# LoRA merge: one fp32r product over 48 stacked rows in place of native products over 16, and six staging slots in place of eight

## The chip, the cores and the metric

The kernel runs on one core of one Trainium2 chip. The metric is the device time of one execution in microseconds (us). The medians of a few executions are compared; executions of one kernel agree within a few tenths of a per cent.

## The reference, cut to what matters

Two macaron blocks: half a feed-forward layer, an attention layer, half a feed-forward layer, each behind a layer norm and added to x. The feed-forward layers have 1376 hidden channels. Those of the second block carry LoRA factors of rank 16 on each of their three weights (gate, up, down).

```python
x = L0_attn_inputs                      # 8 sequences x 256 tokens x 512
x = x + 0.5 * _L0_ffn_ref(_layernorm(x), ...)
x = x + _L0_attn_ref(_layernorm(x), ...)
x = x + 0.5 * _L0_ffn_ref(_layernorm(x), ...)
x = x + 0.5 * _L1_ffn_ref(_layernorm(x), ...)
x = x + _L1_attn_ref(_layernorm(x), ...)
x = x + 0.5 * _L1_ffn_ref(_layernorm(x), ...)

def _matmul_lora(x, w, a, b, scale=1.0):          # every product of _L1_ffn_ref
    out = jnp.einsum('bsd,hd->bsh', x, w)
    out = out + jnp.einsum('bsr,hr->bsh', jnp.einsum('bsd,rd->bsr', x, a), b) * scale
    return out
```

The change touches only how the second block's weights are put together: for gate and up, W[hidden, model] + b a, with b 1376 x 16 and a 16 x 512; for down, W[model, hidden] + b a, with b 512 x 16 and a 16 x 1376.

## The kernel before, in words

**Phases.** `program` (line 1739) runs five phases: f0 (first feed-forward), a0 (first attention), f01 (the last half layer of block 0 and the first of block 1), a1, f1. All activations stay in SBUF. Weights come by DMA through two stage buffers and are split on GpSimd into a high part and a low rest of type fp32r; each product is then three fp32r matmuls (high x high, low x high, high x low; `PASSES`), all of them with 256 or 512 moving columns. A matmul on operands of plain float32 is called native here.

**The LoRA merge.** During a0 the kernel computes the merged weights W + b a of the second block and writes them to HBM, from where f01 and f1 load them like any weight. There are 33 tiles of 128 x 512 (`MERGE_TILES`, line 1634): gate, up, down of m = 0, then of m = 1, and so on to m = 10. For each tile `merge_traffic` (line 1670, on SP's queue) loads the raw tile into one of `MERGE_SLOTS` slots; `MergeTensor.product` (line 1707) makes b a in a PSUM bank; `merge_vector` (line 1728) adds it to the slot; SP stores the slot to HBM. A store waits for the merge of its tile. Behind it SP waits for the store half a ring earlier and issues the load that takes that slot. A gate or up product (line 1722) is four matmuls with 128 columns of a as weights and 128 columns of b as moving operand; a down product (line 1719) is one matmul with 512 moving columns. The factors are native, 16 rows each, gate's at partition 0, up's at 32, down's at 64 (`FACTOR_ROWS`), loaded by six DMAs after f0's last product.

**Order of the work.** The order of a0 is written out by hand: on every engine a function `step(i, c)` gives its work for sequence i and unit c, with c from 0 to 3. Steps start at (-2,3); the work of sequence 0 begins with three convolutions in steps (-1,0) and (-1,1) (`convolve`, 36 matmuls each, line 687), then query/key products (6 matmuls each), scores, values, transposes, and an output projection per sequence. `MERGES` (line 649) says how many merge products go to each step and to which of its three places:

```python
MERGES = {(-1, 0): (0, 2, 2), (-1, 1): (1, 0, 2), (-1, 2): (1, 0, 2), (-1, 3): (1, 0, 2), (0, 0): (1, 1, 2),
          (0, 1): (1, 0, 1), (0, 2): (0, 0, 1), (0, 3): (1, 0, 1), (1, 0): (1, 0, 1), (1, 1): (1, 0, 1),
          (1, 2): (0, 0, 1), (1, 3): (1, 0, 1), (2, 0): (1, 0, 1), (2, 1): (1, 0, 1)}
```

The first place lies between the two query/key products of a step, the second behind the convolution or token transposes, the third at the step's end. TensorE and VectorE use the same table. In place 3, products that use bank 7 first wait until the bank's last content is out.

**Waits.** Each product waits until the PSUM bank's former product has been merged. `merge_bank` (line 662) lets the products alternate between banks 6 and 4 up to step (0,0), use bank 6 in step (0,1) and bank 7 from then on. If the product just before used the same bank, the wait is for that one's merge. `settle` (before convolutions, token transposes and the like) waits until all products issued so far have been merged. ScalarE and VectorE take their work strictly in the order of their own `step`: on ScalarE the high part or output of a convolution, the query and key outputs, exponentials; on VectorE the low rests, masks, maxima, sums, and the merges.

**Memory.** Slots 0 to 3 lie in space that f0 no longer needs, 4 to 7 and the factors in f0's hidden tiles (`M.spare`, `M.factors_at`).

**Start.** SP issues x, then three constants (ident, mask, parity), then the scales (`ffn_scales`, the last is ad) and the first weights. VectorE's first work waits for the constants, for x and for ad.

## Time and profile before

| | us |
|---|---|
| median of three executions | 2325.54 |
| lowest and highest | 2324.9, 2327.5 |
| the profiled execution | 2326.58 |
| span of its trace | 2324.6 |

The span runs from the first instruction to the last; the execution's time has some 2 us around it. Engines in the profile: PE is TensorE's matmuls, PEld its weight loads (beside PE), DVE is VectorE, ACT ScalarE, POOL GpSimd, SP the queue that issues DMAs. In rows of the timeline the first number is the start, the second the duration; durations of matmuls overlap, since they are pipelined, so the cost of one in a stream is the distance between starts. A bracket names the idle time ahead of an instruction and what ended it.

### The profile page before, as it was taken

Reading aid. Unit: us, or ns where it says so; the run is one execution under the profiler, and the core shown is the slowest. Engines: PE = TensorE matmul, PEld = TensorE weight load, DVE = VectorE, ACT = ScalarE, POOL = GpSimd, SP = SyncE. Lnnn points to the kernel's source line nnn. Section 1 sums busy time; section 2 is a strip of 40 time slices with the busy share of each in tenths; the row PEclk is TensorE's granted clock in tenths of the full one; section 3 lists DMA queues with packets and bytes.
Section 4 is the critical chain, followed back from the end, with each engine's and each line's share of the span. In section 5 each row is a group of like instructions: output and inputs, shape, how many; then the busy total and the mean of one; then the engine's idle time right before and its main releaser. Section 6 shows DMA issues by size and latency. Waiting matters only on the chain.

```text
span 2324.6 us, 35994 instructions
## 1 busy us (share of the span) xinstructions
PE 2244.0 (97%) x13942; PEld 1857.7 (80%) x13942; DVE 1016.7 (44%) x2530; ACT 717.0 (31%) x1548; POOL 768.2 (33%) x670
## 2 busy tenths in 40 slices
PE   6999999999999899999999999989999998999999
PEld 5888887887888688888888888878878786888887
DVE  2233243565656523323322223377777775232221
ACT  1112111344445312211111111156666663112111
POOL 5500042233434760002710002357666667600000
PEclk9999999999999999999999999999999999999999
DMA  5200022421000230001300000100000002200000
GB/s 162 74 0 0 0 55 75 137 73 49 1 0 1 60 88 1 1 0 28 99 25 0 0 0 23 50 2 2 2 3 2 2 2 61 77 19 18 0 19 18
DMA packets 39717, 71.24 MB, mean 31 GB/s; under 512 B 5248, under 2 KB 7040, under 8 KB 39584
## 3 DMA queue, kind: packets, MB, share of 16 engines
q1 hardware_dynamic: 38000, 66.28, 9.6%
q10 hardware_dynamic: 1584, 3.15, 0.4%
q8 instruction: 89, 1.46, 0.3%
q14 instruction: 44, 0.36, 0.1%
HBM read 56.76 MB, written 12.65 MB: 30 GB/s over the span
## 4 chain that ended last, share of the span: by engine, by line
PE 86%; DVE 7%; issue 3%; ACT 2%; POOL 1%; DMA 0%; DVEq 0%; SPq 0%; POOLq 0%; ACTq 0%
PE ps L227 41%; PE ps L244 20%; PE ps L687 7%; PE ps L1290 4%; PE ps L1328 3%; PE ps L1313 2%; PE ps L1299 2%; PE ps L1344 2%; PE ps L212 1%; DVE sb_a_p L1548 1%; PE ps L1361 1%; PE ps L1722 1%; DVE sb_a_sums L1004 1%; PE ps L765 1%; POOL sb_a_p L621 1%
## 5 line engine op out<-in xcount | busy, mean ns | idle before, releaser
L227 PE MATMUL ps<-sb_ffn_xT_hi,sb_ffn_gate_hi 128*128 128x512 f32 (+1 forms) x704 | 275.6, 392 | 2.8 <-DVE sb_ffn_xT_lo L348 2.8
L244 PE MATMUL ps<-sb_ffn_down_hi,sb_ffn_hT_hi 128*128 128x512 f32 (+1 forms) x704 | 276.6, 393 | 0.0
L227 PE MATMUL ps<-sb_ffn_xT_lo,sb_ffn_gate_hi 128*128 128x512 f32 (+1 forms) x704 | 275.0, 391 | 0.0
L227 PE MATMUL ps<-sb_ffn_xT_hi,sb_ffn_gate_lo 128*128 128x512 f32 (+1 forms) x704 | 274.8, 390 | 0.0
L244 PE MATMUL ps<-sb_ffn_down_hi,sb_ffn_hT_lo 128*128 128x512 f32 (+1 forms) x704 | 274.3, 390 | 0.0
L227 PE MATMUL ps<-sb_ffn_xT_hi,sb_ffn_up_lo 128*128 128x512 f32 (+1 forms) x704 | 274.2, 389 | 0.0
L227 PE MATMUL ps<-sb_ffn_xT_lo,sb_ffn_up_hi 128*128 128x512 f32 (+1 forms) x704 | 274.2, 389 | 0.0
L244 PE MATMUL ps<-sb_ffn_down_lo,sb_ffn_hT_hi 128*128 128x512 f32 (+1 forms) x704 | 274.1, 389 | 0.0
L227 PE MATMUL ps<-sb_ffn_xT_hi,sb_ffn_up_hi 128*128 128x512 f32 (+1 forms) x704 | 274.0, 389 | 0.0
L302 ACT ACTIVATE sb_ffn_hT_hi<-sb_ffn_act 128x512 fp32r<-128x512 f32 (+1 forms) x176 | 111.2, 632 | 523.1 <-DVE sb_ffn_act L361 523.1
L361 DVE SCALAR_TENSOR_TENSOR sb_ffn_act<-ps,sb_ffn_act 128x512 f32<-128x512 f32 (+1 forms) x88 | 60.8, 691 | 430.8 <-PE ps L227 430.8
L361 DVE SCALAR_TENSOR_TENSOR sb_ffn_act<-ps,sb_ffn_au,sb_ffn_act 128x512 f32<-128x512 f32 (+1 forms) x88 | 66.0, 750 | 392.8 <-PE ps L227 391.3
L162 POOL TENSOR_SCALAR sb_ffn_var_eps<-sb_ffn_mv 128x4 f32<-128x4 f32 x16 | 3.2, 197 | 690.1 <-DVE sb_ffn_mv L329 689.7
L364 DVE TENSOR_TENSOR sb_ffn_hT_lo<-sb_ffn_act,sb_ffn_hT_hi 128x512 fp32r<-128x512 f32 (+1 forms) x176 | 136.1, 773 | 122.8 <-ACT sb_ffn_hT_hi L302 122.8
L1240 POOL TENSOR_TENSOR sb_a_p<-sb_a_p,sb_a_recip 128x512 f32<-128x512 f32 (+1 forms) x128 | 185.2, 1468 | 2.7 <-DVE sb_a_recip L1563 2.6
L227 PEld LDWEIGHTS ps<-sb_ffn_xT_hi,sb_ffn_gate_hi 128*128 128x128 f32 (+1 forms) x704 | 130.8, 186 | 33.3 <-DVE sb_ffn_xT_lo L348 3.4
L227 PEld LDWEIGHTS ps<-sb_ffn_xT_hi,sb_ffn_gate_lo 128*128 128x128 f32 (+1 forms) x704 | 130.9, 186 | 30.0
L244 PEld LDWEIGHTS ps<-sb_ffn_down_hi,sb_ffn_hT_lo 128*128 128x128 f32 (+1 forms) x704 | 132.1, 188 | 27.9
L227 PEld LDWEIGHTS ps<-sb_ffn_xT_lo,sb_ffn_gate_hi 128*128 128x128 f32 (+1 forms) x704 | 131.0, 186 | 29.2
L227 PEld LDWEIGHTS ps<-sb_ffn_xT_hi,sb_ffn_up_lo 128*128 128x128 f32 (+1 forms) x704 | 130.4, 185 | 29.5
L227 PEld LDWEIGHTS ps<-sb_ffn_xT_lo,sb_ffn_up_hi 128*128 128x128 f32 (+1 forms) x704 | 130.4, 185 | 29.4
L244 PEld LDWEIGHTS ps<-sb_ffn_down_hi,sb_ffn_hT_hi 128*128 128x128 f32 (+1 forms) x704 | 132.2, 188 | 27.2
(174 smaller groups left out, 4535.8 us busy)
## 6 DMA issues: line engine op xcount, KB each, us to landing
sb_ffn_stage<-in_L_gate SPq DMA_DIRECT2D x20, 256.0 KB, 2.7
sb_ffn_stage<-in_L_up SPq DMA_DIRECT2D x20, 256.0 KB, 2.7
sb_ffn_stage<-in_L_down SPq DMA_DIRECT2D x20, 256.0 KB, 2.6
sb_ffn_stage<-merged_gate SPq DMA_DIRECT2D x20, 256.0 KB, 2.7
sb_ffn_stage<-merged_up SPq DMA_DIRECT2D x20, 256.0 KB, 2.7
sb_ffn_stage<-merged_down SPq DMA_DIRECT2D x20, 256.0 KB, 2.6
sb_a_stage<-in_a_w SPq DMA_DIRECT2D x18, 256.0 KB, 2.7
out<-sb_x SPq DMA_DIRECT2D x4, 1024.0 KB, 4.3
```

Of the source, the lines that this page charges most:

```text
L227: last = pe.matmul(ps[0:width(m), 2 * (m % 2) + i, :], w[a][:, c:c + width(m)], M.xT[b][:, k, :], start=(k == 0 and q == 0), stop=(k == KD ...
L244: last = pe.matmul(ps[:, 4 + t, :], M.hT[a][0:width(m), m % HR, t * P:(t + 1) * P], M.down[b][0:width(m), m, :], start=(m == 0 and q == 0) ...
L302: act.activation(M.hT[0][0:r, m % HR, :], M.act[0:r, m % 2, :], ACT.Copy).then_inc(s.h_hi, 1)
L361: dve.scalar_tensor_tensor(out=a, in0=ps[0:r, 2 * (m % 2) + 1, :], scalar=scale, in1=a, op0=ALU.mult, op1=ALU.mult).then_inc(s.h, 1)
L364: dve.tensor_tensor(M.hT[1][0:r, m % HR, :], a, f32(M.hT[0][0:r, m % HR, :]), ALU.subtract).then_inc(s.h_lo, 1)
L687: last = pe.matmul(out, left(a), right(b), start=(j == 0 and q == 0), stop=(j == n - 1 and q == 2))
L1240: pool.tensor_tensor(rows_of(n, u), rows_of(n, u), per_head(M.recip, u, n), ALU.mult).then_inc(s.p, 1)
L1290: last = pe.matmul(ps[:, 7, n * SEQ:(n + 1) * SEQ], M.w[w][k][a][:, t * P:(t + 1) * P], M.xT[b][:, k, :], start=(k == 0 and q == 0), stop= ...
L1299: last = pe.matmul(ps[:, 7, t * SEQ:(t + 1) * SEQ], M.xT[a][:, k, t * P:(t + 1) * P], M.w["wv"][k][b][:, h * SEQ:(h + 1) * SEQ], start=(k ...
L1313: last = pe.matmul(ps[:, j, qt * P:(2 * qt + 1) * P], M.q[rows, t % 2, e, qt * P:(qt + 1) * P], M.k[rows, t % 2, 0:(qt + 1) * P], start=Tr ...
L1328: last = pe.transpose(ps[:, 4 + (3 * u + n) % 2, j * P:(j + 1) * P], M.p[:, u % PBUFS, j, n * P:(n + 1) * P], C.ident[:, :])
L1344: last = pe.matmul(ps[2 * HD1 * j:2 * HD1 * (j + 1), 6, kt * P:SEQ], M.vx[:, kt, UH * t + j, 2 * HD1 * e:2 * HD1 * (e + 1)], pT[:, u % 2, ...
```

## The change

The factors become fp32r and are stacked three times: 48 rows that hold (high, low, high) of the one factor and (high, high, low) of the other, so that one fp32r matmul over 48 rows sums the three passes. The stacks are loaded as three plain copies by four DMAs: gate at partitions 0 to 47 and up at 64 to 111 of the same two tensors, down at 0 to 47 of two others. Twelve parts (256 or 344 columns wide) are then rewritten in place: ScalarE rounds a part to fp32r (`factor_scalar`), VectorE subtracts the high part where a row wants the low one, by a per-row factor of 0 or -1 (`factor_vector`, constant `minus_hi`, a fourth constant DMA at the start). Parts 0 to 5 stand in step (-1,0) behind the first convolution's output, 6 and 7 behind the second's, 8 to 11 in step (-1,1) behind the third's. Each product waits for the parts that it reads. The stacks take the space of slots 4 to 7, so there are six slots, two of them in the down weights' space. The table drops the two products of place 2 in (-1,0), puts two into place 1 of (-1,1), and two into place 3 of (0,1). The parts of the diff left out pass the new function through and raise the count of constants from 48 to 64.

```diff
@@ -516,8 +516,10 @@
     M.stages = Memory(nc, F.stage_at).put("a0_stage", [P, 2, D])
     M.stage = [M.stages[:, i, :] for i in range(2)]
     M.spare = [F.zone["gate"][1] + 9 * TILE_BYTES, F.zone["up"][1] + 9 * TILE_BYTES, F.stage_at,
-               F.stage_at + TILE_BYTES] + [F.hT_at + i * TILE_BYTES for i in range(4)]
-    M.factors_at = F.hT_at + 4 * TILE_BYTES
+               F.stage_at + TILE_BYTES] + [mem.at + i * TILE_BYTES for i in range(2)]
+    assert mem.at + 2 * TILE_BYTES <= F.down_end
+    M.factors_at = F.hT_at
+    M.narrow_spare = [F.zone[n][part] + 10 * TILE_BYTES for n in ("gate", "up") for part in range(2)]
     return M
 
 
@@ -646,8 +648,8 @@
         last.then_inc(s.t_done, 1)
 
 
-MERGES = {(-1, 0): (0, 2, 2), (-1, 1): (1, 0, 2), (-1, 2): (1, 0, 2), (-1, 3): (1, 0, 2), (0, 0): (1, 1, 2),
-          (0, 1): (1, 0, 1), (0, 2): (0, 0, 1), (0, 3): (1, 0, 1), (1, 0): (1, 0, 1), (1, 1): (1, 0, 1),
+MERGES = {(-1, 0): (0, 0, 2), (-1, 1): (2, 0, 2), (-1, 2): (1, 0, 2), (-1, 3): (1, 0, 2), (0, 0): (1, 1, 2),
+          (0, 1): (1, 0, 2), (0, 2): (0, 0, 1), (0, 3): (1, 0, 1), (1, 0): (1, 0, 1), (1, 1): (1, 0, 1),
           (1, 2): (0, 0, 1), (1, 3): (1, 0, 1), (2, 0): (1, 0, 1), (2, 1): (1, 0, 1)}
 
 
@@ -657,6 +659,14 @@
         return range(0)
     first = sum(sum(n) for at, n in MERGES.items() if at < (i, c)) + sum(MERGES[i, c][:place])
     return range(first, first + MERGES[i, c][place])
+
+
+FACTORS_AT = {(-1, 0, 0): range(0, 6), (-1, 0, 1): range(6, 8), (-1, 1, 1): range(8, 12)}
+
+
+def factors_at(i, c, place):
+
+    return FACTORS_AT.get((i, c, place), range(0)) if isinstance(i, int) else range(0)
 
 
 def merge_bank(u):
...
@@ -941,6 +951,8 @@
             tokens(i + 2, 1)
         if c == 0 and exists(i + 1):
             convolved(i + 1, 0)
+        for j in factors_at(i, c, 0):
+            factor(j)
         n, u = unit_of(i, c - 1)
         if exists(n):
             outputs(n, u)
...
@@ -1630,18 +1648,31 @@
 
 
 RANK = 16
-MERGE_SLOTS = 8
+MERGE_SLOTS = 6
 MERGE_TILES = [(kind, m) for m in range(NM) for kind in ("gate", "up", "down")]
-FACTOR_ROWS = {"gate": 0, "up": 32, "down": 64}
+STACK = 3 * RANK
+WIDE_PART, NARROW_PART = INTER // 4, D // 2
+FACTOR_PARTS = ([("narrow", 0, j * NARROW_PART, NARROW_PART) for j in range(2)] + [("wide", 0, 0, WIDE_PART),
+                ("wide", 1, 0, WIDE_PART)] + [("narrow", 1, j * NARROW_PART, NARROW_PART) for j in range(2)]
+                + [("wide", q, j * WIDE_PART, WIDE_PART) for j in range(1, 4) for q in range(2)])
+FACTOR_HI = 4
+
+
+def parts_needed(kind, m):
+
+    q = int(kind == "down")
+    last = min((m * P + width(m) - 1) // WIDE_PART, 3)
+    return max(FACTOR_PARTS.index(("wide", q, last * WIDE_PART, WIDE_PART)),
+               FACTOR_PARTS.index(("narrow", q, NARROW_PART, NARROW_PART))) + 1
 
 
 def merge_sems(sem, tag):
     s = Fields()
     s.raw_in = [sem(f"{tag}_raw_in{i}") for i in range(MERGE_SLOTS)]
     s.stored = [sem(f"{tag}_stored{i}") for i in range(MERGE_SLOTS)]
-    (s.factors_in, s.product, s.merged) = (
+    (s.factors_in, s.factor_hi, s.factors, s.product, s.merged) = (
         sem(f"{tag}_{n}") for n in (
-            "factors_in", "product", "merged"))
+            "factors_in", "factor_hi", "factors", "product", "merged"))
     return s
 
 
@@ -1649,12 +1680,16 @@
     M = Fields()
     M.slot = [nc.alloc_sbuf_tensor_at(f"sb_merge_slot{i}", [P, D], FP32, offset=at) for i, at in enumerate(M0.spare)]
     mem = Memory(nc, M0.factors_at)
-    M.narrow, M.wide = mem.put("merge_narrow", [P, D]), mem.put("merge_wide", [P, INTER])
+    M.stack = {n: [mem.put(f"merge_{n}{q}", [P, c], FP32R) for q in range(2)] for n, c in (("narrow", D), ("wide", INTER))}
+    M.raw = {n: [nc.alloc_sbuf_tensor_at(f"sb_merge_raw_{n}{q}", [P, c], FP32, offset=mem.where[f"merge_{n}{q}"])
+                 for q in range(2)] for n, c in (("narrow", D), ("wide", INTER))}
+    M.hi = [nc.alloc_sbuf_tensor_at(f"sb_merge_hi{i}", [P, WIDE_PART], FP32R, offset=at)
+            for i, at in enumerate(M0.narrow_spare)]
     M.factor = {}
-    for kind, row in FACTOR_ROWS.items():
-        rows = slice(row, row + RANK)
-        M.factor[f"{kind}_a"] = (M.wide if kind == "down" else M.narrow)[rows, :]
-        M.factor[f"{kind}_b"] = (M.narrow if kind == "down" else M.wide)[rows, :]
+    for kind, q, row in (("gate", 0, 0), ("up", 0, 64), ("down", 1, 0)):
+        rows = slice(row, row + STACK)
+        for n, name in (("a", "wide" if kind == "down" else "narrow"), ("b", "narrow" if kind == "down" else "wide")):
+            M.factor[f"{kind}_{n}"] = M.stack[name][q][rows, :]
     return M
 
 
@@ -1677,8 +1712,9 @@
     for u in range(4):
         load(u)
     sp.wait_ge(f.acc_done, NG * GT * passes)
-    for n, dst in M.factor.items():
-        sp.dma_start(dst, A[f"L1_{n}"]).then_inc(s.factors_in, 16)
+    for n, parts in M.raw.items():
+        for q in range(2):
+            sp.dma_start(parts[q][0:factor_rows(q), :], A[f"L1_{n}{q}"]).then_inc(s.factors_in, 16)
     for u in range(4, MERGE_SLOTS):
         load(u)
     for u, tile in enumerate(MERGE_TILES):
@@ -1708,8 +1744,7 @@
         pe, ps = self.pe, self.ps
         kind, m = MERGE_TILES[u]
         a, b = self.M.factor[f"{kind}_a"], self.M.factor[f"{kind}_b"]
-        if u == 0:
-            pe.wait_ge(self.s.factors_in, 16 * len(self.M.factor))
+        pe.wait_ge(self.s.factors, parts_needed(kind, m))
         if bank == merge_bank(u - 1):
             pe.wait_ge(self.s.merged, u)
         elif u >= 2:
@@ -1725,6 +1760,34 @@
         self.issued = u + 1
 
 
+def factor_rows(q):
+
+    return P if q == 0 else STACK
+
+
+def factor_scalar(act, s, M, j):
+
+    name, q, at, n = FACTOR_PARTS[j]
+    rows = factor_rows(q)
+    if j == 0:
+        act.wait_ge(s.factors_in, 64)
+    if j >= FACTOR_HI:
+        act.wait_ge(s.factors, j - FACTOR_HI + 1)
+    act.activation(M.hi[j % FACTOR_HI][0:rows, 0:n], M.raw[name][q][0:rows, at:at + n], ACT.Copy)\
+        .then_inc(s.factor_hi, 1)
+
+
+def factor_vector(dve, s, M, C, j):
+
+    name, q, at, n = FACTOR_PARTS[j]
+    rows, left = factor_rows(q), (name == "narrow") == (q == 0)
+    stack = M.stack[name][q][0:rows, at:at + n]
+    dve.wait_ge(s.factor_hi, j + 1)
+    dve.scalar_tensor_tensor(out=stack, in0=f32(M.hi[j % FACTOR_HI][0:rows, 0:n]),
+                             scalar=C.minus_hi[0:rows, 0:1] if left else C.minus_hi[0:rows, 1:2], in1=M.raw[name][q][0:rows, at:at + n],
+                             op0=ALU.mult, op1=ALU.add).then_inc(s.factors, 1)
+
+
 def merge_vector(dve, s, M, ps, u, bank):
 
     rows, n = merge_shape(*MERGE_TILES[u])
...
@@ -1809,7 +1872,8 @@
         @block.sync
         def _(sp):
             x_load(sp, 0)
-            for dst, n in ((C.ident, "ident"), (C.mask, "mask"), (C.parity, "parity")):
+            for dst, n in ((C.ident, "ident"), (C.mask, "mask"), (C.parity, "parity"),
+                           (C.minus_hi, "minus_hi")):
                 sp.dma_start(dst[:, :], A[n]).then_inc(const_in, 16)
             for n, (p, s, chain_) in enumerate(run):
                 if chain_ and n == 0:
...
@@ -1937,8 +2006,11 @@
     a = {"x": g("L0_attn_inputs").reshape(TOK, D)}
     a["L0_gate"], a["L0_up"], a["L0_down"] = tiles(g("L0_ffn_Wg")), tiles(g("L0_ffn_Wu")), g("L0_ffn_Wd").T
     a["L1_gate"], a["L1_up"], a["L1_down"] = tiles(g("L1_ffn_gate_w")), tiles(g("L1_ffn_up_w")), g("L1_ffn_down_w").T
-    for n in ("gate", "up", "down"):
-        a[f"L1_{n}_a"], a[f"L1_{n}_b"] = g(f"L1_ffn_{n}_a"), g(f"L1_ffn_{n}_b").T
+    three = lambda w: np.tile(w, (3, 1))
+    pad = lambda w: np.concatenate([three(w), np.zeros((64 - STACK, w.shape[1]), np.float32)])
+    a["L1_narrow0"] = np.concatenate([pad(g(f"L1_ffn_{n}_a")) for n in ("gate", "up")])
+    a["L1_wide0"] = np.concatenate([pad(g(f"L1_ffn_{n}_b").T) for n in ("gate", "up")])
+    a["L1_wide1"], a["L1_narrow1"] = three(g("L1_ffn_down_a")), three(g("L1_ffn_down_b").T)
     for n in ("ag", "au"):
         v = g(f"L0_ffn_{n}")
         a[n], a[n + "_tail"] = v[:full].reshape(NM - 1, P).T, v[full:].reshape(-1, 1)
@@ -1958,6 +2030,8 @@
     causal = np.triu(np.full((P, P), -1e30, np.float32), 1)
     a["mask"] = np.concatenate([np.zeros((P, P), np.float32), causal], axis=1)
     a["parity"] = (np.arange(P)[:, None] // HD1 % 2 == np.arange(2)).astype(np.float32) * np.float32(SCALE1)
+    piece = np.arange(P) % 64 // RANK
+    a["minus_hi"] = -np.stack([piece == 1, piece == 2], axis=1).astype(np.float32)
     return {k: np.ascontiguousarray(v) for k, v in a.items()}
 
 
```

## Rows read from the trace of the kernel before

**Rows 1.** Page, part 1: busy time, share of the span, instructions of each engine.

```profile
PE 2244.0 (97%) x13942; PEld 1857.7 (80%) x13942; DVE 1016.7 (44%) x2530; ACT 717.0 (31%) x1548; POOL 768.2 (33%) x670
```

**Rows 2.** Stretches: length, busy (instructions) PE PEld DVE ACT POOL, granted clock, DMA, GB/s.

```profile
436.00:570.00 134.00, 128.10 (x1061) 109.76 (x1060) 78.46 (x115) 52.90 (x106) 47.37 (x27) 1.00 0.24 76
570.00:742.00 172.00, 165.15 (x1464) 146.11 (x1463) 104.10 (x150) 85.46 (x168) 70.72 (x40) 1.00 0.01 4
```

**Rows 3.** Timeline of PE (start, duration): first matmul of three successive projections.

```profile
517.45 0.40 PE L687 MATMUL ps<-sb_a_w_hi,sb_a_att_hi 128*128 128x512 f32 x1
...
569.78 0.40 PE L687 MATMUL ps<-sb_a_w_hi,sb_a_att_hi 128*128 128x512 f32 x1
...
612.64 0.40 PE L687 MATMUL ps<-sb_a_w_hi,sb_a_att_hi 128*128 128x512 f32 x1
```

**Rows 4.** Line 1722 (gate, up): records, ns min/median/max, first and last start.

```profile
L1722 PE MATMUL ps<-sb_merge_wide,sb_merge_narrow x176: 270/270/551, 401.6 to 556.5; 16*128 16x128 f32 x160, 16*128 16x96 f32 x16
```

**Rows 5.** Timeline of PE: a pair (L1719 down), a gate or up, a down.

```profile
408.64 0.69 PE L1719 MATMUL ps<-sb_merge_narrow,sb_merge_wide 16*128 16x512 f32 x1
...
409.79 0.39 PE L687 MATMUL ps<-sb_a_cv_hi,sb_a_w_hi 128*128 128x256 f32 x1
...
410.69 1.15 PE L1722 MATMUL ps<-sb_merge_wide,sb_merge_narrow 16*128 16x128 f32 x8
411.77 0.39 PE L687 MATMUL ps<-sb_a_cv_hi,sb_a_w_hi 128*128 128x256 f32 x1
...
444.71 1.12 PE L1719 MATMUL ps<-sb_merge_narrow,sb_merge_wide 16*128 16x512 f32 x2
445.76 0.50 PE L687 MATMUL ps<-sb_a_w_hi,sb_a_cv_hi 128*128 128x512 f32 x1
```

**Rows 6.** Stretches, PE and PEld of one line: L244, L687, L645 (transposes).

```profile
386.37:391.97 5.60, 5.60 (x24) 4.41 (x24) 1.00 0.52 184
...
404.17:408.55 4.38, 4.38 (x36) 4.33 (x36) 1.00 0.33 122
...
385.58:386.37 0.79, 0.79 (x8) 0.79 (x7) 1.00 0.76 143
```

**Rows 7.** SP's queue at the start; the chain of work (start, us).

```profile
2.22 0.43 SPq L1813 DMA_DIRECT2D sb_parity<-in_parity  x1
...
4.61 4.45 DMA sb_ffn_ad<-in_ad
```

**Rows 8.** Timeline of PE: second convolution; first and last burst of the middle.

```profile
404.17 0.39 PE L687 MATMUL ps<-sb_a_xT_hi,sb_a_w_hi 128*128 128x256 f32 x1 [0.90 <-DVE sb_merge_slot L1734]
...
423.51 0.69 PE L1719 MATMUL ps<-sb_merge_narrow,sb_merge_wide 16*128 16x512 f32 x1
...
463.74 1.15 PE L1722 MATMUL ps<-sb_merge_wide,sb_merge_narrow 16*128 16x128 f32 x8
```

**Rows 9.** Timelines of DVE and ACT, early steps; last line: all merges (ns min/median/max).

```profile
402.36 0.48 DVE L966 SCALAR_TENSOR_TENSOR sb_a_cv_lo<-ps,sb_a_bias,sb_a_cv_hi 128x256 fp32r<-128x256 f32 x1 [3.91 <-ACT sb_a_cv_hi L889]
...
410.80 0.47 ACT L889 ACTIVATE sb_a_q<-ps,sb_a_bias 128x256 f32<-128x256 f32 x1 [1.58 <-PE ps L687]
411.17 0.47 ACT L889 ACTIVATE sb_a_k<-ps,sb_a_bias 128x256 f32<-128x256 f32 x1
...
L1734 DVE TENSOR_TENSOR sb_merge_slot<-ps,sb_merge_slot x33: 558/691/692, 402.8 to 567.2; 128x512 f32<-128x512 f32 x30, 128x384 f32<-128x384 f32 x2, 96x512 f32<-96x512 f32 x1
```

**Rows 10.** SP's queue: first factor DMA; DMA issues: KB each, median us to landing.

```profile
392.15 0.33 SPq L1681 DMA_DIRECT2D sb_merge_narrow<-in_L_gate_a  x1
...
sb_merge_slot<-in_L_gate SPq DMA_DIRECT2D x10, 256.0 KB, 4.3
```

**Rows 11.** Stretches around the lower granted clock, columns as in rows 2.

```profile
424.00:436.00 12.00, 11.30 (x70) 9.23 (x67) 6.97 (x10) 5.80 (x11) 3.79 (x2) 0.72 0.47 152
428.00:432.00 4.00, 4.00 (x26) 3.55 (x26) 0.19 (x1) 2.96 (x4) 0.00 (x0) 0.50 0.81 273
```

**Rows 12.** Timeline of PE: an up product in the third place, its wait.

```profile
472.74 0.37 PE L1722 MATMUL ps<-sb_merge_wide,sb_merge_narrow 16*128 16x128 f32 x1 [0.76 <-DVE sb_a_xT_lo L978]
```

## What the change does to the time: the prediction

> **What bounds the kernel now.** The page's busy line comes first: TensorE is busy for 97% of the span [rows 1]; the other engines are under half. All merge work lies in one stretch, so the next view is the busy time by stretches [rows 2]: from 436 to 570 us, where most of the 33 merge products run, and from 570 to 742, where the same attention loop runs without them, TensorE is busy 96%, VectorE 59 and 61%, ScalarE 39 and 50%. So this stretch is worth what TensorE's own queue is worth. The loop's pace shows the price of a merge directly: from one first product of the projection to the next it takes 52.33 us with seven merge bursts in it and 42.86 us with none [rows 3], so (52.33 - 42.86) / 7 = 1.35 us a burst, of which about 1.07 is the product and the rest waits and the change of operand shape. The 42.86 us loop also says that no other engine needs the time that merges take: a shorter product can be collected there.
>
> Then the products. The native ones make two records for each matmul: 176 for the 88 gate and up matmuls [rows 4]. From the first record to the next matmul behind it, a lone gate or up product takes 411.77 - 410.69 = 1.08 us and a lone down product 445.76 - 444.71 = 1.05 us; a down and a gate product issued together take 409.79 - 408.64 = 1.15 us for both [rows 5], as their factors lie in different rows of the array (64 and 0) and run side by side. Later such pairs take about 1.09.
>
> **What an fp32r product costs.** Down is one matmul of 512 moving columns. 24 fp32r matmuls of that width take 5.60 us, 0.23 each [rows 6]. Gate and up are four matmuls of 128 moving columns, each with its own 128 columns of weights. No row shows an fp32r matmul so narrow, so its price is bounded. 36 at 256 columns take 4.38 us, 0.12 each; eight float32 transposes of 128 columns, each with its own weights too, take 0.79 us, 0.10 each [rows 6]. From 256 to 512 columns 0.11 us is added; taken on down to 128 columns that gives 0.065, the lower end. The upper end is two native records, 2 x 0.107 = 0.214. I take 0.11, between the two nearest rows: the transposes share the width and the weight load, the 256-column matmuls the type. So four make 0.44.
>
> The lone native product of eight records has 1.08 - 8 x 0.107 = 0.22 us beyond its records, down's about 0.2 [rows 5]. That belongs to the change from 128 rows to few and back, which remains; I keep 0.22 and 0.20. After the change: gate or up alone 0.66, down alone 0.43, down with gate or up 0.23 + 0.44 + 0.20 = 0.87, since down's 48 rows and gate's are the same rows and no longer run side by side.
>
> On that last point the Trainium skill speaks against the change: "TensorEngine Tiling", section "Theoretical Speedup", allows up to fourfold concurrency for a contraction of at most 32 and twofold up to 64. The trace agrees for 16 rows (two products in 1.15 us). Were pairs still fully side by side, four of them would save 4 x 0.23 = 0.9 us more than in my sum. "TensorE: Matmul & The Clock Gate", section "Back-to-back issue gap", gives about 81 ns for a sustained 128-column matmul; by it the sum below would be about 17 x 4 x 0.029 = 2.0 us lower, and no row here shows it.
>
> **Part by part.**
> Start. One more constant DMA (minus_hi) stands on SP ahead of the scales. The span's first chain runs through these issues to the landing of ad (4.61 us, plus 4.45), for which VectorE waits; parity's issue took 0.43 us [rows 7]. An equal one: +0.4 (0 to 0.5).
>
> First steps, (-1,0) to (-1,2). Here products move and factor work appears. Now gate 0 and up 0 stand between the first and second convolution, and the second starts at 404.17 after waiting for VectorE to merge them [rows 8]. Without them it starts when the first one's rest is out: 402.36 + 0.48 [rows 9], about 402.95, 1.2 us earlier. The twelve factor parts (256 or 344 columns) are one copy on ScalarE and one rest on VectorE each. ScalarE's 256-column operations follow each other by 0.37 us [rows 9], so 0.50 for 344; VectorE's are alike (0.48 alone). Parts 0 to 5: 2.6 us on each engine, from 402.2 to about 405.5, under the second convolution, which keeps TensorE until 407.3: free. That cover needs the factors in SBUF by then. Four DMAs of 1.3 MB take the place of six of 0.36 MB, issued from 392.15 on [rows 10]; the queues moved 273 GB/s from 428 to 432 us [rows 11], so they land near 399. Slack 3 us.
> Behind the second convolution: gate 0 and up 0, 1.1 us, to 408.5. On VectorE now queue the convolution's rest, parts 6 and 7, then the two merges (0.69 each alone [rows 9], 0.6 in a row), so merge 0 is done at about 410.2 and merge 1 at 410.8. Down 0 and gate 1 wait for these. TensorE idles about 1 us, finishes the second query and key product at 412.2 and starts the third convolution at 412.4. After it, parts 8 to 11 (2 us on each engine) stand ahead of the merges of up 1 and down 1 on VectorE, and ahead of the query and key outputs on ScalarE. TensorE runs up 1, down 1 and one query and key product until 418.4, then gate 2 must wait for merge 4: convolution's rest at 418.0, parts to 420.0, merge to 420.7. That is 2 us idle. From gate 2 (0.66) on through query/key, scores, transposes and values, the third place of step (-1,2) comes at about 424.6; before it was at 423.51 [rows 8]. So +1.1 for this stretch, and nine products are behind it where ten were. Bounds: -1 (the parts overlap better) to +3 (the slot loads, below).
>
> Middle, from there to step (0,1). Before: 1.09, 1.30, 1.26, 1.08, 1.05, 1.64, 1.05 and 1.08 = 9.55 us (eight bursts, read as in rows 5, the first starting at 423.51, the last at 463.74 [rows 8]) for eleven products. After: four lone gate or up and four pairs for twelve, 4 x 0.66 + 4 x 0.87 = 6.12. Saved 3.4. But the bank plan follows the table: the products of step (0,1) now start at number 16 and all three use bank 6, so its second product in the third place waits for the merge of the one before it: 0.39 until its last column is out, then some 0.1 + 0.69 + 0.1 by VectorE, 1.3 us, of which 0.3 stand in the burst anyway: +1.0. Net -2.4.
>
> Tail, fourteen lone products from up 6 to down 10. Nine gate or up, 1.08 - 0.66 = 0.42 each; five down, 1.05 - 0.43 = 0.62: 3.8 + 3.1 = -6.9. Half of these have a wait ahead of them, as 0.76 us for VectorE's token rest [rows 12], which is the bank's and stays; the others have none.
>
> Six slots. A slot's next load is now issued three merges ahead, not four. Loads take some 4.3 us to land [rows 10] and merges come by twos per step of about 12 us, so in the tail nothing waits. In the burst of steps (-1,2) and (-1,3), where DMA is busiest, VectorE may wait 0 to 2 us for a tile, with everything queued behind that merge; taken as 0.
>
> Clock. From 428 to 432 us the granted clock is at the lower level, 1.2 GHz (0.50 of full), and over 424 to 436 it averages 0.72 [rows 11]: 12 x 0.28 = 3.4 us lost, after a stretch of thin native products and short waits. The changed order has one idle stretch of 2 us some 8 us earlier. I take one such dip after the change as before it: 0, bounds -3.4 (none) and +3.4 (two).
>
> Sum: 0.4 + 1.1 - 2.4 - 6.9 = -7.8 us. The profiled execution took 2326.58 us (span 2324.6), 1.0 above the median 2325.54; 2326.58 - 7.8 = 2318.8, by the median 2317.7, which I give.
>
> **Rivals.**
> Native price: a 128-column fp32r matmul costs as much as two native records, 0.214. Only down's products gain. 17 gate and up products from step (-1,2) on cost 17 x 4 x 0.104 = 7.1 us more, the first five some 0.4: the sum is -0.3, 2325.2. For it: no fp32r matmul of this kernel has fewer than 256 moving columns, so nothing shows the narrow price. Against it: the transposes at 0.10.
> Streaming alone: 0.065 a matmul, the weight loads hidden as at 256 columns. 17 x 4 x 0.045 = 3.1 us less: -10.9, 2314.6. Against it: weight loads of 128 columns keep PEld busy 4.33 of 4.38 us at 36 and all 0.79 us of the transposes [rows 6], so these streams leave no room for a faster one.
> Clock, the slower side: in the first steps TensorE is idle more often while fp32r products make it busy for less; if it stays at 1.2 GHz there, each such microsecond loses half. Beyond 7.8 us saved and 4.65 to be told apart, this decides from 12.5 / 0.5 = 25 us more at the lower level between 402 and 447. For it: the dip of rows 11, whose stretch has TensorE busy for 11.3 of 12 us. Against: 3.4 us lost at half speed is under 7 us long, and the stretch from 436 to 570 stays at 1.00 [rows 2]. At 30 us it gives 2325.5 - 7.8 + 15 = 2332.7.
> That the instruction stays two records per matmul is the native price again.
>
> **How the numbers follow.** 0.2% of 2325.5 us is 4.65 us, about what a measurement here can tell from no change. Chances: forecast 0.55 (2317.7; its own range 2313 to 2323 by the clock and the slots), native price 0.22, streaming 0.15, clock 0.08. The forecast falls within 0.2% when a second dip comes, some 0.11 of its 0.55. Faster: 0.44 + 0.15 + 0.03 (native price without the dip, with the start free) = 0.62; slower 0.07; same 0.31. The range goes from streaming without the dip (-14.3, 2311.2) to native price with a wait for tiles (2327).
>
> **What would show it.** 88 + 11 merge matmul records in place of 198; a lone gate or up burst of 0.66 us and a down burst of 0.43; the loop's pace of 52.33 down to about 49; the second convolution at about 403; idle time of about 2 us ahead of gate 2, released by VectorE; a wait in the third place of step (0,1); the first statistics 0.4 us later. A gate burst of about 1.07 would mean the native price. What would make the forecast wrong in sum: more time at the lower clock between 402 and 447, or merges waiting for DMA in six slots.

## The result and the profile after

The changed kernel takes 2319.9 us (median of twelve, 2317.2 to 2323.8) against 2328.35 for the one before (2324.9 to 2331.85): ratio 0.9969 [0.9961, 0.9977], about 7 us faster. Its profiled execution took 2323.77 us, among its longest. The page's first lines and the merge products' two lines (columns as in [rows 1] and [rows 4]):

```profile
span 2322.0 us, 35837 instructions
PE 2233.3 (96%) x13843; PEld 1854.5 (80%) x13843; DVE 1024.4 (44%) x2542; ACT 721.1 (31%) x1560; POOL 767.7 (33%) x670
...
L1757 PE MATMUL ps<-sb_merge_wide,sb_merge_narrow x88: 217/272/440, 410.7 to 561.3; 48*128 48x128 f32 x80, 48*128 48x96 f32 x8
...
L1754 PE MATMUL ps<-sb_merge_narrow,sb_merge_wide x11: 468/492/500, 413.5 to 570.8; 48*128 48x512 f32 x10, 48*96 48x512 f32 x1
```

99 records have gone, 88 + 11 remain in place of 176 + 22. TensorE is busy 10.7 us less, but the span is only 2.6 us shorter: TensorE stands idle 8 us longer. The timeline of PE shows a pair, a lone gate or up, a lone down and three successive projections, as [rows 5] and [rows 3] did:

```profile
422.70 0.32 PE L1757 MATMUL ps<-sb_merge_wide,sb_merge_narrow 48*128 48x128 f32 x1
422.72 0.50 PE L1754 MATMUL ps<-sb_merge_narrow,sb_merge_wide 48*128 48x512 f32 x1
422.87 0.49 PE L1757 MATMUL ps<-sb_merge_wide,sb_merge_narrow 48*128 48x128 f32 x3
423.29 0.38 PE L697 MATMUL ps<-sb_a_cv_hi,sb_a_w_hi 128*128 128x256 f32 x1
...
463.47 0.66 PE L1757 MATMUL ps<-sb_merge_wide,sb_merge_narrow 48*128 48x128 f32 x4
464.06 0.39 PE L697 MATMUL ps<-sb_a_cv_hi,sb_a_w_hi 128*128 128x256 f32 x1
...
509.82 0.50 PE L1754 MATMUL ps<-sb_merge_narrow,sb_merge_wide 48*128 48x512 f32 x1 [0.38 <-DVE sb_a_cv_lo L980]
510.25 0.39 PE L697 MATMUL ps<-sb_a_cv_hi,sb_a_w_hi 128*128 128x256 f32 x1
...
525.24 0.39 PE L697 MATMUL ps<-sb_a_w_hi,sb_a_att_hi 128*128 128x512 f32 x1
...
573.94 0.39 PE L697 MATMUL ps<-sb_a_w_hi,sb_a_att_hi 128*128 128x512 f32 x1
...
616.77 0.39 PE L697 MATMUL ps<-sb_a_w_hi,sb_a_att_hi 128*128 128x512 f32 x1
```

Gate or up costs 0.59 us where it cost 1.08, down 0.43 for 1.05, and up with down 0.59. The loop with seven bursts takes 48.70 us for 52.33; without merges 42.83, as before.

The rest of the first attention is read from its waits (PE, 396 to 480 us; total, times, longest) and from stretches around the lower granted clock:

```profile
PE ps L1757 <- DVE sb_merge_slot L1797: 4.8, 4, 2.2
PE ps L697 <- DVE sb_x L376: 3.5, 1, 3.5
PE ps L697 <- DVE sb_a_cv_lo L980: 2.0, 3, 1.3
PE ps L788 <- POOL sb_a_p L623: 1.5, 1, 1.5
PE ps L697 <- ACT sb_a_v L917: 1.3, 1, 1.3
```
```profile
396.50:403.50 7.00, 5.58 (x26) 5.58 (x27) 4.18 (x11) 0.00 (x0) 1.22 (x2) 0.52 0.85 224
414.00:421.00 7.00, 6.92 (x33) 6.83 (x34) 1.38 (x2) 0.84 (x2) 0.00 (x0) 0.53 0.55 191
427.40:430.90 3.50, 3.50 (x25) 3.05 (x24) 1.49 (x3) 0.84 (x2) 0.00 (x0) 0.51 1.00 313
444.50:451.30 6.80, 6.80 (x38) 6.23 (x38) 4.10 (x7) 1.78 (x3) 2.19 (x2) 0.50 0.70 231
475.00:478.60 3.60, 3.60 (x20) 3.48 (x18) 2.09 (x4) 1.44 (x3) 0.00 (x0) 0.53 0.84 266
```

The granted clock falls to the lower level (1.2 GHz, 0.50) five times; before it fell twice, around 428 us [rows 11] and here:

```profile
396.00:399.60 3.60, 3.60 (x20) 3.60 (x19) 2.42 (x8) 0.00 (x0) 0.97 (x2) 0.53 0.82 269
```

The first of the five begins in a wait of 3.46 us that ends at 397.92, the others stand behind waits: 1.26, 0.48 and 0.69 at 406.22, 411.83 and 413.48; 2.23 at 426.49; 1.31 and 1.52 at 440.27 and 442.77; 1.35 at 474.06. Time lost (stretch times one minus granted clock) up to the last merge is 13.1 us, before 5.1.

Stage by stage in the two profiles (us; third place and tail as the prediction has them; the tail counts from the start of the last matmul ahead of its first product):

| stretch | before | after | difference | predicted |
|---|---|---|---|---|
| start to the first convolution | 395.59 | 397.92 | +2.3 | +0.4 |
| to the third place of (-1,2) | 27.92 | 33.97 | +6.1 | +1.1 |
| middle | 41.31 | 42.73 | +1.4 | -2.4 |
| from there to the tail | 6.88 | 8.18 | +1.3 | 0 |
| tail | 95.36 | 88.42 | -6.9 | -6.9 |
| to the last projection | 231.40 | 230.89 | -0.5 | 0 |
| second attention (code unchanged) | 440.6 | 434.7 | -5.9 | 0 |

In this pair the start and the first attention together end 3.7 us later than before. What the span gained came from the second attention, which the change doesn't touch. (It counts from the first query product to the last output product.)

### The profile page after: what moved, and what is told of

Its sections match the earlier page's. It is cut to its first block, busy times and chain, and to the rows that moved or that the text cites. A ratio compares the mean times of both kernels' runs of the same rounds, so it can differ in the third digit from the quotient of the medians.

```text
span 2322.0 us, 35837 instructions
## 1 busy us (share of the span) xinstructions
PE 2233.3 (96%) x13843; PEld 1854.5 (80%) x13843; DVE 1024.4 (44%) x2542; ACT 721.1 (31%) x1560; POOL 767.7 (33%) x670
## 4 chain that ended last, share of the span: by engine, by line
PE 85%; DVE 7%; issue 3%; ACT 2%; POOL 2%; DMA 0%; SPq 0%; DVEq 0%; POOLq 0%; ACTq 0%
PE ps L227 41%; PE ps L244 20%; PE ps L697 7%; PE ps L1308 4%; PE ps L1346 3%; PE ps L1331 2%; PE ps L1317 2%; PE ps L1362 2%; PE ps L212 1%; DVE sb_a_p L1566 1%; PE ps L1379 1%; PE ps L775 1%; DVE sb_a_sums L1018 1%; POOL sb_a_p L623 1%; PE ps L803 1%
## 5 line engine op out<-in xcount | busy, mean ns | idle before, releaser
L244 PE MATMUL ps<-sb_ffn_down_hi,sb_ffn_hT_hi 128*128 128x512 f32 (+1 forms) x704 | 276.4, 393 | 0.0
L244 PE MATMUL ps<-sb_ffn_down_hi,sb_ffn_hT_lo 128*128 128x512 f32 (+1 forms) x704 | 274.2, 389 | 0.0
L244 PE MATMUL ps<-sb_ffn_down_lo,sb_ffn_hT_hi 128*128 128x512 f32 (+1 forms) x704 | 274.1, 389 | 0.0
L227 PEld LDWEIGHTS ps<-sb_ffn_xT_hi,sb_ffn_gate_hi 128*128 128x128 f32 (+1 forms) x704 | 131.0, 186 | 33.1 <-DVE sb_ffn_xT_lo L348 3.4
L244 PEld LDWEIGHTS ps<-sb_ffn_down_hi,sb_ffn_hT_lo 128*128 128x128 f32 (+1 forms) x704 | 132.2, 188 | 27.7
L227 PEld LDWEIGHTS ps<-sb_ffn_xT_hi,sb_ffn_up_hi 128*128 128x128 f32 (+1 forms) x704 | 130.6, 186 | 29.4
```

The costliest lines, as they stand in the source:

```text
L227: last = pe.matmul(ps[0:width(m), 2 * (m % 2) + i, :], w[a][:, c:c + width(m)], M.xT[b][:, k, :], start=(k == 0 and q == 0), stop=(k == KD ...
L244: last = pe.matmul(ps[:, 4 + t, :], M.hT[a][0:width(m), m % HR, t * P:(t + 1) * P], M.down[b][0:width(m), m, :], start=(m == 0 and q == 0) ...
```

## The experiments

**Repeats.** The changed kernel and the one before, with no edit.

> The changed kernel once more, to see what of its trace is the kernel's and what is the clock's. Theory (the products' shorter stay in TensorE's queue is the gain): the loop with seven merge bursts takes 48.7 us again and the loop without 42.9, the wait ahead of gate 2 is again about 2.2 us; the ratio to the kernel before is 0.997, within 0.001. Rival (the gain of the first comparison came from fewer stretches at the lower clock in the second attention, by chance): the ratio goes to 0.999 or above and the stretch from the first convolution to the last projection of the first attention is no shorter than before, 402.9 us, once the time at the lower clock is taken out.

> The kernel before once more, for a second trace of it. Both theories: 52.3 us for the loop with seven bursts and 42.9 without; the time at the lower clock differs from the first trace by up to 10 us at unforeseen places, and the time follows by half of that.

Measured: the changed kernel 2321.63 us, 0.9966 [0.9953, 0.9978]. Up to the third place of (-1,2) 33.75 us, middle 42.75, second attention 434.6: the same account. The kernel before: 2326.66 us in one execution; 30.17, 40.43 and 437.3. Its first stretch varies with the clock (4.3 us lost here, 1.7 above), its middle ran without a fall. The start scatters too: here the first convolution begins at 396.69 us in the changed kernel (397.92 above) and at 396.17 in the one before (395.59 above), so the table's +2.3 is +0.5 in this pair. Start and first attention together here gain 1.5 us.

**Price alone.** Stacks, parts, order and slots of the changed kernel, with native products.

```diff
-                last = pe.matmul(ps[:, bank, k * w:(k + 1) * w], a[:, k * P:(k + 1) * P], b[:, m * P:m * P + w],
+                last = pe.matmul(ps[:, bank, k * w:(k + 1) * w], f32(a[:, k * P:(k + 1) * P]), f32(b[:, m * P:m * P + w]),
...
```

> The changed kernel with the same stacks, but the products taken as native float32 over the 48 rows; parts, table, slots as in the changed kernel. Theory (price of the product): a lone gate or up burst goes from 0.59 to 1.08 us, a down burst from 0.42 to 1.05, so the fourteen lone bursts cost 9 x 0.49 + 5 x 0.63 = 7.6 us, pairs on the same rows up to 1 us each: 8 to 12 us above the changed kernel, ratio to the kernel before 1.000 to 1.003. Rival (products are hidden by other engines' chains): within 3 us of the changed kernel, ratio 0.997 to 0.998.

Measured: 2328.97 us, 0.9998 [0.9989, 1.0007], 7.3 us above the changed kernel, a little less than the 8 to 12 expected. Two records per matmul again, the loop back at its old pace (first matmuls of two projections, timeline of PE):

```profile
527.54 0.40 PE L697 MATMUL ps<-sb_a_w_hi,sb_a_att_hi 128*128 128x512 f32 x1
...
579.87 0.40 PE L697 MATMUL ps<-sb_a_w_hi,sb_a_att_hi 128*128 128x512 f32 x1
```

So the type is worth 0.9998 - 0.9966 = 0.0032, some 7 us, and everything else of the change together about nothing (-2.6 to +1.6 us by the interval). By stages, against the repeat of the changed kernel, the native products take 6.9 us more in the tail (95.33) and 2.9 more in the middle (45.69), but 2.8 less up to the third place of (-1,2) (30.93): there the clock costs them 2.8 us and the fp32r products 7.8.

**Factor parts moved back.**

```diff
-FACTORS_AT = {(-1, 0, 0): range(0, 6), (-1, 0, 1): range(6, 8), (-1, 1, 1): range(8, 12)}
+FACTORS_AT = {(-1, 0, 0): range(0, 8), (0, 0, 0): range(8, 10), (0, 2, 1): range(10, 12)}
```

> Factor parts 6 and 7 move up beside parts 0 to 5 (under the second convolution), 8 and 9 to step (0,0), 10 and 11 to step (0,2), ahead of the products that first read them. Theory (the parts queued ahead of the merges on VectorE make gate 2 wait): its wait of 2.23 us falls under 0.7, the first scores come about 2 us earlier, and the kernel is 1.5 to 2.5 us faster than the changed one: ratio about 0.996. Rival (the first units' softmax chain over ScalarE, VectorE and GpSimd sets the pace there whatever TensorE does): the wait goes, but the time up to step (0,1) stays within 0.5 us.

Measured: 2321.47 us, 0.9965 [0.9953, 0.9977], as without the edit. Gate 2 now waits 0.28 us, and from the first convolution to the first value product it takes 25.8 us in place of 33.1, a gain of 7.3 where 2 were expected; but from there to the last merge it takes 147.4 in place of 139.8. New waits stand there (timeline of PE):

```profile
449.67 0.58 PE L697 MATMUL ps<-sb_a_xT_hi,sb_a_w_hi 128*128 128x256 f32 x1 [2.50 <-DVE sb_merge_slot L1797]
...
483.38 0.76 PE L1754 MATMUL ps<-sb_merge_narrow,sb_merge_wide 48*128 48x512 f32 x1 [2.21 <-DVE sb_merge_slot L1797]
```

The wait ahead of gate 2 can be moved; it then stands elsewhere, with 10.2 us lost to the clock behind the first value product in place of 5.1.

**The bank wait.** Step (0,1)'s third product goes to place 2.

```diff
-          (0, 1): (1, 0, 2), ...
+          (0, 1): (1, 1, 1), ...
```

> The changed kernel with the second product of the third place of step (0,1) moved to that step's second place, so that two products of bank 6 no longer stand directly behind one another. Theory (the bank's merge is waited for): the wait of 1.35 us there goes, the first attention is 1.0 to 1.5 us shorter at equal clock, and the dip of the clock behind it goes too. Rival (the wait covers one that follows): under 0.3 us.

Measured: 2326.04 us, 0.9993 [0.9984, 1.0002]: by the ratios some 6 us worse than with the wait, where it should have been 1.0 to 1.5 us better. The wait in the third place is gone; this one came:

```profile
470.56 0.66 PE L803 MATMUL ps<-sb_a_pT,sb_a_v 128*64 128x128 f32 x3 [5.09 <-DVE sb_merge_slot L1797]
```

`settle` ahead of the weighing of values asks for all merges; the new product's merge stands on VectorE behind the reciprocals, masks and maxima of the unit.

**The constant.** `minus_hi` is loaded ahead of the factors, not at the start.

```diff
-            for dst, n in (..., (C.parity, "parity"), (C.minus_hi, "minus_hi")):
+            for dst, n in (..., (C.parity, "parity")):
...
+    sp.dma_start(C.minus_hi[:, :], A["minus_hi"]).then_inc(s.factors_in, 16)
     sp.wait_ge(f.acc_done, NG * GT * passes)
```

> The changed kernel with the constant minus_hi loaded just ahead of the factors, and three constants at the start as in the kernel before. Theory (its issue stood in the chain to the landing of ad): the first statistics come 0.6 to 1.3 us earlier, at 9.8 us, and the kernel is faster than the changed one by as much. Rival (ad lands when the queues allow, whatever the number of issues): no change of the first statistics.

Measured: 2317.78 us, 0.996 [0.9946, 0.9973]; the interval overlaps that of the repeat. The first timeline row of VectorE, in the changed kernel and here (before: 9.20):

```profile
10.53 0.43 DVE L405 TENSOR_SCALAR sb_ffn_ad<-sb_ffn_ad 128x512 f32<-128x512 f32 x1 [10.53 <-DMA sb_ffn_ad<-in_ad]
```
```profile
9.50 0.43 DVE L405 TENSOR_SCALAR sb_ffn_ad<-sb_ffn_ad 128x512 f32<-128x512 f32 x1 [9.50 <-DMA sb_ffn_ad<-in_ad]
```

But this pair alone says too much. In the repeat of the changed kernel, with the constant at the start as well, the row is:

```profile
9.67 0.43 DVE L405 TENSOR_SCALAR sb_ffn_ad<-sb_ffn_ad 128x512 f32<-128x512 f32 x1 [9.67 <-DMA sb_ffn_ad<-in_ad]
```

Over all traces of this document the first operation starts at 9.67 to 10.53 us with the constant at the start (six traces, mean 10.03) and at 9.04 to 9.62 without it (eight, mean 9.37). So the theory's sign holds, and the constant costs some 0.7 us there; the issue itself takes 0.60 to 0.74. That the whole kernel is faster by as much is not shown.

**These three edits together** (no other edit).

> Parts late, constant late and table changed together, without added matmuls. Theory (each removes a wait of its own, the clock gives part of it back): 2 to 4 us faster than the changed kernel, ratio about 0.995. Rival (the first units' chain over the other engines sets the pace, the clock takes the rest): within 1 us of the changed kernel.

Measured: 2325.58 us, 0.9992 [0.9983, 1.0001], slower than the changed kernel, which neither expectation had. The table's loss (some 6 us alone) outweighs the rest.

**Waits filled.** 27 matmuls of 512 columns into an unused bank, nothing read from them, where TensorE would wait: 5 ahead of the second convolution, 3, 9 and 4 ahead of the first places of (-1,1), (-1,2), (-1,3), 6 ahead of the token transposes of (0,0).

```diff
+    def fill(n):
+        for _ in range(n):
+            pe.matmul(ps[:, 3, :], M.w[0][0][:, 0:P], M.w[1][0][:, :], start=True, stop=True)
...
```

> The changed kernel with 27 matmuls of 512 columns into an unused bank, whose results nothing reads, put ahead of the places where TensorE waited in the first steps: 5 ahead of the second convolution, 3, 9 and 4 ahead of the first place of steps (-1,1) to (-1,3), 6 ahead of the transposes of step (0,0). Theory (the lower clock follows the idle spells of the new order): the time lost at the lower clock between the first convolution and the first values falls from 7.9 us to under 4.5, and the kernel is 2 to 5 us faster than the changed one, though it computes more. Rival (the clock there is chance, or follows the thin products themselves): the loss stays at 6 to 8 us and the kernel is 0 to 2 us slower by the added matmuls.

Measured: 2314.99 us, 0.9942 [0.9929, 0.9956], though TensorE does more. Stretches, from the first convolution on:

```profile
397.40:403.50 6.10, 6.09 (x30) 6.09 (x31) 2.85 (x8) 0.00 (x0) 1.22 (x2) 0.55 0.76 198
403.50:470.00 66.50, 61.83 (x467) 53.48 (x466) 39.26 (x62) 26.29 (x55) 15.76 (x9) 0.98 0.41 135
```

Behind 403.5 one fall is left in this stretch, from 467.8 us on, behind the bank wait; up to the third place of (-1,2) it takes 29.7 us in place of 33.97, the middle 39.76 in place of 42.73. The fall at 397 stays, behind the 3.46 us wait that wasn't filled. So most of the time lost there follows the waits, not chance and not the products, which are the same.

**That wait filled too,** with `const_late`'s edit: 14 matmuls between the first feed-forward and the first convolution, and 6, behind a wait for VectorE's last read of their bank, between the two products of (0,1)'s third place.

```diff
+            if (i, c, place) == (0, 1, 2) and u == merges_at(i, c, place)[1]:
+                pe.wait_ge(s.pT_d, 2)
+                fill(6)
...
+                if p == "a0":
+                    pe.wait_ge(s.w_split, W0_COLS // D)
+                    for _ in range(14):
+                        pe.matmul(ps[:, 0, :], attn[p][0].w[0][0][:, 0:P], attn[p][0].w[1][0][:, :], start=True, stop=True)
...
```

> The run with 27 added matmuls, and besides: minus_hi loaded ahead of the factors, 14 more such matmuls between the first feed-forward and the first convolution (where every trace so far shows 3.46 us idle and the lower clock behind it), 6 between the two products of step (0,1)'s third place (1.35 us idle). Theory (idle spells bring the lower clock): both remaining losses in the first attention go, 1.7 to 3.4 us each, and the start gives 0.5 to 1.3: 3 to 6 us faster than the run with 27, ratio 0.992 to 0.993. Rival (only the longest gaps matter and those are already filled): within 1.5 us of it.

Measured: 2313.4 us, 0.9947 [0.9933, 0.9961], the lowest median, but not told apart from `filled` by ratio: the 3 to 6 us expected did not come. Its profiled execution (2310.53 us) is the fastest of its five; in it the whole stretch keeps 2.4 GHz:

```profile
395.50:522.00 126.50, 118.79 (x952) 102.43 (x952) 78.80 (x123) 51.95 (x107) 38.50 (x23) 1.00 0.35 113
```

Up to the third place of (-1,2) it takes 27.21 us, the middle 39.96. Not every wait brings a fall: TensorE still waits 1.30 us for ScalarE's values at 431.18, and the clock stays up.

**One part alone in the kernel before.** Six slots; then the new table with native products in eight slots; then twelve one-column operations on VectorE at the places of the factor parts, with their own wait and no use.

```diff
-MERGE_SLOTS = 8
+MERGE_SLOTS = 6
```

> The kernel before with six slots in place of eight, nothing else. Theory (loads land in time with three merges of lead): no change, ratio 0.999 to 1.001, and no wait of VectorE's merges for a load. Rival (in the crowded first steps the merges wait for tiles): 1 to 3 us slower, with waits of the merges for DMA between 424 and 450 us.

```diff
-MERGES = {(-1, 0): (0, 2, 2), (-1, 1): (1, 0, 2), ... (0, 1): (1, 0, 1),
+MERGES = {(-1, 0): (0, 0, 2), (-1, 1): (2, 0, 2), ... (0, 1): (1, 0, 2),
```

> The kernel before with the changed kernel's table of merges (and so its banks), native products, eight slots, no parts. Theory (the table by itself takes the first two products out of the second convolution's way, but adds the wait of two products in one bank in step (0,1)): the wait of about 1.3 us appears there, the second convolution starts 1 us sooner after the first, the whole within 2 us of the kernel before, ratio 0.9995 to 1.001. Rival (the table is part of the gain): 2 us or more faster.

```diff
+PAD_AT = {(-1, 0, 0): range(0, 6), (-1, 0, 1): range(6, 8), (-1, 1, 1): range(8, 12)}
...
+                    def pad(j):
+                        dve.wait_ge(s.zeros, 4)
+                        dve.scalar_tensor_tensor(out=M_ffn.bn[:, j // 6, j % 6:j % 6 + 1], in0=C.mask[:, 0:1], scalar=C.parity[:, 0:1],
...
```

> The kernel before with twelve one-column operations on VectorE at the places of the changed kernel's factor parts, each behind a wait long met, writing a statistics buffer that nothing reads then; merges, slots and products untouched. In every trace of the old products' kernels the loop of the second attention has VectorE idle twice (once in one of them) for 5.3 us with no releaser in the profile, and the second attention takes 437 to 441 us; in every trace with the factor parts that idle time is absent and it takes 434 to 435. Theory (those idle times hang on where VectorE's later instructions lie, which twelve more move): they are absent here too, the second attention takes 433.5 to 435.5, and the kernel is 2 to 5 us faster than the one before, ratio 0.998 to 0.999, with nothing changed in the merge. Rival (they come from the changed memory plan or from ScalarE's and TensorE's instructions): they stay, 437 to 441, ratio 0.9995 to 1.0005.

Measured: six slots 2328.12 us, 1.0005 [0.9996, 1.0014], and no merge waits for a DMA. The table 2330.51 us, 1.0017 [1.0008, 1.0026]: slower by more than the 2 us expected, with 14.4 us lost to the clock up to the last merge in its profile (before 5.1), which is one of its two longest executions. The padding 2325.17 us, 0.9991 [0.9981, 1.0]. Its second attention takes 432.6 us for 440.6, but the last projection of its first attention starts at 806.2 us, where the three traces with the old order have 798.5 to 802.1, so the profiled execution as a whole gains 0.5 us. Waits of VectorE from 1500 to 1980 us, before and with the padding (total, times, longest):

```profile
DVE sb_a_pT L1570 <- PE ps L1328: 18.1, 13, 1.8
...
DVE sb_a_pT L1570 <- issue: 10.7, 2, 5.4
```
```profile
DVE sb_a_pT L1577 <- PE ps L1335: 26.7, 15, 3.9
```

Before, VectorE twice stands 5.3 us and more, and the profile names no releaser. Most of that is an ordinary wait: the instruction reads eight transposes of TensorE (L1328, L1335 with the padding), and these end only 3.9 us into the idle time. What is lost lies behind them. TensorE then waits for VectorE, and the clock falls (timelines of PE and DVE, stretch; kernel before, then with the padding):

```profile
1704.19 1.07 PE L1328 MATMUL ps<-sb_ident,sb_a_p 128*128 128x128 f32 x8 [1.92 <-issue]
...
1706.83 0.69 DVE L1570 TENSOR_SCALAR sb_a_pT<-ps 128x512 f32<-128x512 f32 x1 [5.39 <-issue]
...
1713.19 0.73 PE L1277 MATMUL ps<-sb_ident,sb_a_xn 128*128 128x128 f32 x4 [2.05 <-DVE sb_x L1582]
...
1710.00:1720.00 10.00, 7.95 (x62) 5.40 (x61) 7.61 (x35) 4.28 (x12) 5.95 (x5) 0.83 0.01 2
```
```profile
1710.27 1.06 PE L1335 MATMUL ps<-sb_ident,sb_a_p 128*128 128x128 f32 x8 [1.92 <-issue]
...
1711.46 0.69 DVE L1577 TENSOR_SCALAR sb_a_pT<-ps 128x512 f32<-128x512 f32 x1 [3.93 <-PE ps L1335]
...
1717.83 0.66 PE L1284 MATMUL ps<-sb_ident,sb_a_xn 128*128 128x128 f32 x4 [0.62 <-DVE sb_x L1589]
```

With the padding VectorE starts 0.13 us after the transposes end, before 1.57 us after; TensorE's wait behind it is 0.62 us in place of 2.05. So the delay is some 1.4 us, not 5.3, and the fall of the clock adds to it: the second attention loses 8.5 us to the clock before and 1.7 with the padding. In all four traces with the old instructions on VectorE the delay is there at both places (1.3 to 1.75 us); in the ten with the factor parts or the padding it is not (0.12 to 0.14). Twelve more instructions on VectorE, 1300 us earlier, take it away. By the ratio the whole padded kernel gains 2 us, the lower end of the 2 to 5 expected.

## Why the prediction was right in size and wrong in its account

**Price: right, slightly cautious.** Four matmuls of 128 columns were put at 0.44 and the burst at 0.66; it is 0.59, so about (0.59 - 0.22) / 4 = 0.09 each if the 0.22 is kept. Down came at 0.43 as said, the loop at 48.70 for "about 49". The native price and streaming fall by these rows; `native48` shows what the first would have given. The tail's -6.9 is met to a tenth, by luck: nine bursts save 0.49 and five 0.62, 7.5 us, and three new waits of 0.16 us for VectorE's merges, which the sum did not have, take 0.5 back.

**Pairs: one kind missed.** I said that pairs no longer run side by side. Down with gate, on the same rows, do not: from 460.55 (down) to 461.70 it takes 1.15 us, of which 0.27 is a wait, so 0.88 for 0.87 said (timeline of PE):

```profile
460.55 0.49 PE L1754 MATMUL ps<-sb_merge_narrow,sb_merge_wide 48*128 48x512 f32 x1
460.88 0.56 PE L1757 MATMUL ps<-sb_merge_wide,sb_merge_narrow 48*128 48x128 f32 x4
461.70 0.38 PE L697 MATMUL ps<-sb_a_cv_hi,sb_a_w_hi 128*128 128x256 f32 x1 [0.27 <-DVE sb_a_cv_lo L980]
```

But up stands at rows 64 and down at rows 0: 422.72 starts 0.02 us behind 422.70, both end in 0.59 (the next such pair, at 431.89, in 0.76). "TensorEngine Tiling", section "Theoretical Speedup", of the Trainium skill, allows twofold concurrency for a contraction up to 64. The trace agrees for these pairs (three, each with both starts within 0.02 us).

**First steps: right waits, wrong sum.** Gate 2 waits 2.23 us for the merge behind four parts, as foreseen (2). But the second convolution starts at 406.22, not 403: of the 3.3 us, 2.3 lie ahead of the first convolution, and the rest comes from its lower clock, which lasts to 403.5 us in place of 399.5. +1.1 became +6.1. The step that failed is "I take one such dip after the change as before it: 0". Before there were two falls, one of which, in the first convolution, the sum did not count; after there were three up to 431 us and two behind. Taking the lost time off, both kernels take 25.9 to 26.2 us in two traces each up to the third place of (-1,2): what the account missed here is the clock. That these falls come from the waits is shown by the fillers: with more work in TensorE and the same work elsewhere the stretch shortened by 4 us, and with the 3.46 us wait filled by 6.8. "TensorE: Matmul & The Clock Gate", section "A second HAM failure mode: psum-queue depth-cycling", of the Trainium skill says of another kernel that short idle times between groups of matmuls made the clock swing and cost throughput. These traces agree, with waits of 0.5 to 2.2 us ahead of the falls; a wait of 1.30 us in `best` has none behind it.

**The clock rival** was priced at 25 us more at the lower level between 402 and 447. There were 14.3 (1.6 + 6.8 + 3.4 + 2.5, the falls above as the clock's records bound them) against 6.8 before (3.4 lost at half speed), 7.5 more. So it was a third there: enough to eat the first stretch, not to turn the sign.

**Middle: missed by 3.8 us.** -2.4 became +1.4. The bank wait came as priced (1.35 for 1.3). Without any fall, the middle takes 40.43 us before (second trace) and 39.96 with all fillers, their own work included; by this estimate some 2 of the 3.8 us are not the clock. In their place stand waits for ScalarE's values (1.31 at 440.27) and GpSimd's probabilities (1.52 at 442.77). In the first trace of the kernel before, at the lower clock, the second of these is 0.25 and the first absent; in its second trace, without a fall, they are 1.5 and 0.8. So the first unit's softmax chain ends last whenever TensorE is quick, and a shorter product only waits longer. The argument that "no other engine needs the time that merges take" was read from a late loop; it doesn't hold for the first unit. The same wait of 1.30 us stays in `best` too.

**Start: undersized.** +0.4 became 1.33 at VectorE's first operation in this pair: the issue took 0.60, and ad landed in 5.16 us for 4.45 [rows 7]. The landing is scatter (4.12 to 5.16 us in the six traces with the constant at the start, 4.18 to 4.73 in the eight without), the issue is not, and over all traces the term is some 0.7. Up to the first convolution the two groups' means differ by 1.3 us; no run names a cause for the rest.

**Slots: right,** 0.

**Second attention: not in the account.** -5.9 us in the profiled pair, of which 5.1 are time lost to the clock (8.5 us before, 3.4 after); 433.5 to 435.3 us in the profiles with the parts, 437.3 to 440.6 in those with the old VectorE instructions. `before_pad` puts the extra instructions at 0.0009 of the time, 2 us, with an interval that reaches 1.0.

So the -7.8 was met by luck, by other terms: -7 in the tail as foreseen, +8 to +11 from the start to the tail in place of -0.9, and -3 to -6 where nothing was changed. `native48` says the same of whole executions: the sum had -10.3 for shorter products (3.4 + 6.9) and +2.5 for the rest (0.4 + 1.1 + 1.0); by the ratios it is -7 and about nothing. The sums by stages are from the profiled pairs, which differ by 2.6 and 4.3 us, while the medians differ by more, some 7. Where the rest lies in an execution that wasn't profiled stays open; the clock varies most from profile to profile.

## What to carry to other kernels

A faster instruction in a tuned order pays where the loop is bound by its engine, and its worth can be read there to a fraction of a microsecond; at the pipeline's start it turned into waits here, and TensorE's waits are paid twice where the clock falls behind them. Moving such a wait moved the loss; putting unused matmuls into it gained some 4 to 6 us, more than half of what the change itself gained. Before a gain is put down to an edit, compare the stages that it doesn't touch: here a difference of 3 to 6 us lay more than 900 us behind the tail. And compare two traces of each kernel before a microsecond is explained: the start differed by 1.2 us between two of the same kernel.

## What the runs showed that was not expected

A wait can cost TensorE more than its length: 27 useless matmuls made the kernel faster (0.9942 against 0.9966). And a VectorE instruction can start 1.3 to 1.75 us after what it reads is there, twice in a loop, with nothing in the profile that it waits for; "issue" beside an idle time of 5.3 us did not mean 5.3 us lost. Both places lie where the loop of the second attention (line 1186, three turns) begins its next turn, 105.8 us apart. The trace moves packets of the DMA queue of kind "instruction" in that stretch (2 and 3 on the two such queues from 1699 to 1708 us), but the padded kernel, without the delay, moves 2 and 2 there from 1703.5 to 1712.5. A shift of the stream by twelve instructions removes the delay; whether the engine waited for such transfers was not tried.
